# GpSimd's 512-column elementwise instructions issued as two of 256 columns each, in a fused gated cross-attention network

## What was changed

The masked keys (`keys0`, `keys1` of each narrow attention, 256 instructions in all), the minimum of L2 (`below0` to `below3`, 128) and the normed weights of L1 (`n0` to `n3`, 128) are each issued as two instructions of 256 columns, back to back in the same turn. The second one carries the signal. Data, order of turns and all other engines' programs are the same.

```diff
--- before.py
+++ after.py
@@ -1485,15 +1485,19 @@
         pool.memset(t.v_rows[:, H * (DH + 1):H * (DH + 2)], 0.0)
     pool.memset(v[:, :, DH:DH + 1], 1.0).then_inc(*t.pool.tell(p, f"{l}.ones"))
     for r in range(2):
-        pool.tensor_tensor(t.head_keys[r], t.kT[:, r:r + 1, :].to_broadcast([P, CH, S]),
-                           m.head_rows[:].rearrange("p (h o) -> p h o", o=1).to_broadcast([P, CH, S]), ALU.mult
-                           ).then_inc(*t.pool.tell(p, f"{l}.keys{r}"))
+        for k in range(0, CH, 2):
+            last = pool.tensor_tensor(t.head_keys[r][:, k:k + 2, :], t.kT[:, r:r + 1, :].to_broadcast([P, 2, S]),
+                                      m.head_rows[:, k:k + 2].rearrange("p (h o) -> p h o", o=1).to_broadcast([P, 2, S]),
+                                      ALU.mult)
+        last.then_inc(*t.pool.tell(p, f"{l}.keys{r}"))
         yield
     if l == "L2":
         for c in range(4):
             e = t.e[c % 2].rearrange("p h s -> p (h s)")
             pool.wait_ge(*t.dve.at(p, f"{l}.e{c}"))
-            pool.tensor_scalar(e, e, 0.0, None, ALU.min).then_inc(*t.pool.tell(p, f"{l}.below{c}"))
+            for k in range(0, BANK, D):
+                last = pool.tensor_scalar(e[:, k:k + D], e[:, k:k + D], 0.0, None, ALU.min)
+            last.then_inc(*t.pool.tell(p, f"{l}.below{c}"))
             yield
 
 
@@ -1516,8 +1520,10 @@
     for c in range(4):
         rc = t.tiny[:, 40 + CH * (c % 2):40 + CH * (c % 2 + 1)].rearrange("p (h o) -> p h o", o=1)
         pool.wait_ge(*t.dve.at(p, f"{l}.rc{c}"))
-        pool.tensor_tensor(t.e[c % 2], t.e[c % 2], rc.to_broadcast([P, CH, S]), ALU.mult
-                           ).then_inc(*t.pool.tell(p, f"{l}.n{c}"))
+        for k in range(0, CH, 2):
+            e = t.e[c % 2][:, k:k + 2, :]
+            last = pool.tensor_tensor(e, e, rc[:, k:k + 2, :].to_broadcast([P, 2, S]), ALU.mult)
+        last.then_inc(*t.pool.tell(p, f"{l}.n{c}"))
         yield
```

## The computation

```python
x = x + tanh(g_xattn[0]) * L0_xattn(layernorm(x), ctx_768)   # 16 heads of 16
x = x + tanh(g_ffn[0])   * L0_ffn(layernorm(x))              # ternary weights, conv over tokens
x = x + tanh(g_xattn[1]) * L1_xattn(layernorm(x), ctx_768)   # 16 heads of 64
x = x + tanh(g_ffn[1])   * L1_ffn(layernorm(x))              # 8 experts, top 1
x = x + tanh(g_xattn[2]) * L2_xattn(layernorm(x), ctx_768)   # 16 heads of 16, scores clipped
x = x + tanh(g_ffn[2])   * L2_ffn(layernorm(x))              # causal self-attention, then a gated MLP
x = x + tanh(g_xattn[3]) * L3_xattn(layernorm(x), ctx_768)   # 16 heads of 16
x = x + tanh(g_ffn[3])   * L3_ffn(layernorm(x))              # three low-rank-adapted residual blocks

# the narrow attention; L2 clips the scores to +-10000
attn = softmax(einsum('bhqd,bhkd->bhqk', q, k) * scale)
out = einsum('bhqk,bhkd->bqhd', attn, v).reshape(B, N, D) @ Wo + bo
```

## Baseline

| | |
|---|---|
| time, median of 3 | 2674.74 us (2673.25 to 2676.56) |
| profiled execution's own time | 2694.11 us |
| its span | 2692.9 us |
| TensorE matmul busy | 2484.1 us (92%) |
| TensorE weight load busy | 2026.9 us (75%) |
| VectorE busy | 1967.9 us (73%) |
| ScalarE busy | 1667.6 us (62%) |
| GpSimd busy | 1327.8 us (49%), 2117 instructions |
| granted TensorE clock, mean | 0.982 of full speed |

### Its profile

How to read it: one execution, slowest core, us unless ns; L and a number is a source line. 1 busy time by engine, 2 the same in 40 slices (tenths; PEclk the granted TensorE clock), 3 DMA queues, 4 the chain that set the end, 5 groups by cost and what they waited for, 6 DMA issues and landing times.

```text
span 2692.9 us, 66669 instructions
## 1 busy us (share of the span) xinstructions
PE 2484.1 (92%) x26500; PEld 2026.9 (75%) x26500; DVE 1967.9 (73%) x4666; ACT 1667.6 (62%) x4537; POOL 1327.8 (49%) x2117
## 2 busy tenths in 40 slices
PE   6899989898899999998899989999999989999999
PEld 4777767786677777777677777787777868788887
DVE  7778787869687786966565656667766676668998
ACT  4676767676567667765465555656566565666644
POOL 3232334242544434355664664545545464645777
PEclk9899999999899999999999999999999999999999
DMA  6000000000012221000111221100000000000010
GB/s 197 5 26 8 23 9 21 17 18 15 23 54 60 71 58 41 23 25 17 27 50 50 75 78 31 38 28 19 20 17 20 18 21 18 25 6 25 30 38 28
DMA packets 84191, 92.51 MB, mean 34 GB/s; under 512 B 15333, under 2 KB 77289, under 8 KB 83881
## 3 DMA queue, kind: packets, MB, share of 16 engines
q1 hardware_dynamic: 75432, 59.91, 7.2%
q0 software_dynamic: 8448, 28.34, 3.7%
HBM read 65.36 MB, written 22.85 MB: 33 GB/s over the span
## 4 chain that ended last, share of the span: by engine, by line
PE 48%; DVE 24%; POOL 13%; ACT 9%; issue 4%; DMA 2%; another core or an unknown queue 1%; SPq 0%; DVEq 0%; POOLq 0%; ACTq 0%
PE psum L376 12%; PE psum L369 8%; POOL big L1496 6%; PE psum L404 5%; PE psum L453 5%; DVE tiny L796 4%; PE psum L424 3%; PE psum L597 2%; PE psum L469 2%; ACT big L1310 2%; PE psum L383 2%; PE psum L397 2%; DVE big L815 2%; ACT big L1353 2%; PE psum L591 2%
## 5 line engine op out<-in xcount | busy, mean ns | idle before, releaser
L1310 ACT ACTIVATE big<-big 128x512 f32<-128x512 f32 x512 | 313.1, 630 | 211.3 <-DVE big L815 118.5
L796 DVE TENSOR_REDUCE tiny<-psum 128x8 f32<-128x1024 f32 x256 | 311.7, 1219 | 118.3 <-PE psum L453 112.1
L1471 POOL TENSOR_SCALAR tiny<-mv 128x1 f32<-128x1 f32 x224 | 56.9, 254 | 559.1 <-DVE mv L776 556.8
L424 PEld LDWEIGHTS psum<-ident,big 64*128 64x128 f32 x5120 | 208.6, 141 | 137.7 <-ACT big L1310 72.6
L424 PE MATMUL psum<-ident,big 64*128 64x64 f32 x5120 | 254.4, 232 | 62.2 <-ACT big L1310 41.5
L453 PE MATMUL psum<-head_keys,small 64*128 64x256 f32 x2048 | 286.0, 400 | 21.6 <-POOL head_keys L1488 8.0
L1488 POOL TENSOR_TENSOR head_keys<-big,head_rows 128x512 f32<-128x512 f32 x256 | 267.0, 1052 | 0.2
L815 DVE TENSOR_TENSOR big<-psum,tiny 128x512 f32<-128x512 f32 x384 | 251.3, 682 | 3.4
L1519 POOL TENSOR_TENSOR big<-big,tiny 128x512 f32<-128x512 f32 x128 | 135.1, 1061 | 233.6 <-DVE tiny L851 233.1
L1269 ACT ACTIVATE big<-psum 128x512 f32<-128x512 f32 x384 | 213.1, 600 | 59.7 <-PE psum L424 57.5
L1496 POOL TENSOR_SCALAR big<-big 128x512 f32<-128x512 f32 x128 | 190.8, 1503 | 115.2 <-DVE big L812 115.0
(11 more groups left out here) (340 smaller groups left out, 6638.1 us busy)
## 6 DMA issues: line engine op xcount, KB each, us to landing
ctxT<-in_ctxT SPq DMA_DIRECT2D x64, 128.0 KB, 2.2
after_L_xattn<-x SPq DMA_DIRECT2D x64, 128.0 KB, 1.7
mixture_out<-spare SPq DMA_DIRECT2D x46, 128.0 KB
x_in<-in_x SPq DMA_DIRECT2D x32, 128.0 KB
mixture_in<-xn SPq DMA_DIRECT2D x32, 128.0 KB, 1.7
x_in<-after_L_xattn SPq DMA_DIRECT2D x32, 128.0 KB
w_bits<-after_L_xattn SPq DMA_DIRECT2D x32, 128.0 KB, 2.2
spare<-in_L_w SPq DMA_DIRECT2D x2, 1024.0 KB, 6.4
```

The costliest lines, as they stand in the source:

```text
L424: last = pe.transpose(t.ab[:, half, at:at + P // 2], t.e[c][rows, j, :], m.ident[rows, rows])
L796: dve.tensor_reduce(top, s8, AX.X, ALU.max).then_inc(*t.dve.tell(p, f"{l}.top{r}"))
L1310: last = act.activation(flat, flat, ACT.Exp, scale=DH ** -0.5)
```

## Timing with the edit

Run time went up by 1.3%.

| | before | changed |
|---|---|---|
| time, median of 3 | 2674.74 us | 2708.99 us (2704.95 to 2710.42) |
| ratio | 1 | 1.0126, 95% interval 1.0112 to 1.0139 |
| profiled execution's own time | 2694.11 us | 2710.42 us |
| GpSimd busy | 1327.8 us | 1406.0 us, 2629 instructions |
| VectorE busy | 1967.9 us | 1947.6 us |

The changed kernel is 34 us slower. The profiled execution of before lay 19 us above its timed median, so the two spans (2692.9 and 2709.2 us) differ by less than the times do; what follows takes differences of time from the timed runs and durations from the traces.

The account below looks back on a forecast made before the run. No single engine was taken as the bound: TensorE led at 92% busy, GpSimd held 13% of the last-ending chain. Some 180 instructions at 0.18 us added 32 us, about 24 kept: 2,698 us, range 2,679 to 2,726.

Parts of the forecast that it names:

- its term for the minimum: L2's minimum on GpSimd: 107 instances on the path, each longer by 0.18 us, made 19 us.
- those for the keys and weights: Masked keys and L1's normed weights on GpSimd: about 38 instructions each on the path, 7 us each.
- The price of one more instruction: On GpSimd, 198 ns for one column less about 50 ns overlap: 0.15 to 0.2 us per added instruction.
- two adds of 256 columns: Upper bound for a split GpSimd multiply: 1,476 against 1,052 ns, 0.42 us more, at most 215 us busy time.
- The count by the chain: GpSimd instructions on the chain that ended last: 107 minima, about 38 keys and 38 weights, some 180 together.
- The discount: Across the path, parallel chains as long would absorb some of the 32 us, leaving about 24 us.
- The strongest way to the other side: L2's minimum on GpSimd: halves of 0.65 us would save 21 us, giving about 2,665 us; faster had chance 0.07.

## Afterwards

### Why the prediction was right in its direction and range, and where its steps missed

The prediction said 2,698 us, range 2,679 to 2,726, slower with a chance of 0.84. The kernel took 2,708.99 us: slower, in the range, 34 us where 24 were forecast. That the sum came near is in part luck: its term for the minimum was 8 us too small, those for the keys and weights 7 and 3 us too large, and 8 us were then taken off that should have stayed.

**The cause.** Two GpSimd instructions of 256 columns take about 0.16 us longer than one of 512, because an instruction has about 0.2 us that do not depend on its columns. That is 80.8 us more in the three split groups, and 78.2 us more on GpSimd as a whole. Most of the time lost comes from one quarter of the added instructions, the minimum of L2: with it alone split the kernel was 1.0100 (1.0085 to 1.0116) times as long, 27 us, while the weights alone cost 4 us and the keys alone, half of all added instructions, nothing (0.9999, 0.9990 to 1.0008). The minimum stands between VectorE's subtraction and ScalarE's exponential, and ScalarE's wait for it grew by 21.4 us, from 91.2 to 112.6; in the kernels that left the minimum untouched it was 92.0 to 95.8 us.

**The price of one more instruction: right.** The prediction worked it out from an operation of one column (198 ns) less an overlap, as 0.15 to 0.2 us, and GpSimd's total as 80 to 100 us. Measured were 0.153, 0.170 and 0.155 us, and 78.2 us for the engine, just below. It was also right to take two adds of 256 columns (738 ns each, 0.42 us more than one multiply of 512) for no more than an upper bound. The halves of the multiplies took 623 and 629 ns. The minimum's half took 852 ns, more than the add, but its whole instruction took 1,503 ns, so the pair is dearer by 0.17 us only. That the add is dear because it reads two full operands, as the prediction put it, no run shows. The GPSIMD Engine Reference of the Trainium skill (§3.1) puts GpSimd's higher cost down to software dispatch ahead of each instruction and a loop per element. The trace agrees with that shape, a fixed part of about 0.2 us and 1.7 to 2.5 ns a column.

**The count by the chain: near for the minimum, wrong for the keys.** The prediction read the minimum's 6% of the chain as 107 instances and took 38 each for keys and weights, which at 0.18 us made 19, 7 and 7 us. The minimum cost 27 us and the weights 4 us. Split alone, the keys cost nothing, but not because they had slack. With the key instruction left whole and followed by a single-column multiply, which gives GpSimd the same extra time (38.7 against 36.7 us), the kernel took 1.0039 (1.0026 to 1.0053) times as long, 10 us. The multiply carried the signal there, as the second half does. The split gives those 10 us back by another way, which the prediction did not have.

**The missing term: what the split gives back to VectorE.** VectorE normalises and scales rows in tensor-scalar operations of 128x256. Where one runs beside GpSimd's key instruction it ends about 0.15 us after that has ended: one instance of the scaling took 1.17 us beside a whole instruction and 0.75 us beside a half, with a median of 0.35 us over all (the normalisation's is 0.41 us). This befell VectorE at 33 of the 256 key instructions of the kernel before. With the keys alone split VectorE's busy time fell by 16.4 us, with the weights alone by 4.5 us, with the minimum alone not at all, and with all three by 20.3 us. SBUF — State Buffer of the Trainium skill ("Who interferes with whom") says that VectorE and GpSimd share a pair of ports and that, when VectorE works in a two-port mode, the instruction that issues first holds the pair to its end while the other is blocked. For GpSimd's multiplies the trace agrees with such a lock, 1.17 us against 0.75 us; for its minimum it agrees only in part, as the last section shows, and that the ports are the cause no run here shows. For the whole change the value of this term shows in the kernel with nothing split and a single-column multiply put after each of the 512 instructions, ahead of its signal: with the same busy time on GpSimd (1406.9 against 1406.0 us) it took 1.0178 times the time of before, against 1.0126 for the change. I take the 14 us between the two for what whole instructions keep VectorE from getting back; part of that may also be the slightly different place of the signal in time, so it is an upper figure.

**The discount: wrong.** The prediction took a quarter off the sum of 32 us for parallel chains that would absorb it. At the minimum nothing was absorbed: alone it cost 23 to 31 us, no less than the 21.8 us by which all 128 pairs together grew, on the path or off it. The weights did cost less (4 us) than the 7 us counted, which may be absorption or what VectorE got back; no run separates these. A longer instruction delays more than the engine that waits for its result. With nothing split and those multiplies placed behind the signals, so that no result came later by them directly, the kernel still took 1.0101 (1.0086 to 1.0117) times the time of before, 27 of the 48 us that the same multiplies cost ahead of the signal. Engines take the lanes' turns in a fixed order, so whatever GpSimd does next starts later, and what waits for that does too. VectorE's normalisation waited 96.5 us in total for GpSimd's reciprocal root in that kernel and 95.7 us in the changed one. That is more than the 80.1 us of before, but the kernels with the keys or the weights alone split, which lost 0 and 4 us, show 90.2 and 89.7 us, so only some 6 us of the growth go with the loss. That the later start carries the 27 us is therefore argued and not shown step by step.

**The strongest way to the other side** was that the minimum might run at a better rate in short instructions (0.65 us a half), and it did not happen. A half took 0.852 us, of which 201 ns are fixed and 2.54 ns go to each column: the minimum is dearer per column than the multiplies, and no better in halves.

**Open.** Why 128 minima of 0.170 us more cost 27 us (23 to 31) rather than at most 21.8, and how much of the 27 us is the later signal and how much the later start of what follows on GpSimd: the multiply behind the signal was not tried at the minimum alone. TensorE's granted clock was 0.976 in the changed kernel and 0.980 with the minimum alone split, against 0.981 and 0.985 in the two kernels that lost least, and TensorE's busy time 2496.1 and 2487.1 against 2480.5 and 2473.4 us with the same instructions. In the traces from 1,160 us on, the granted clock stood at the lower of its two levels for 22 us with the minimum alone split and for 41 us in the changed kernel, against 10 and 8 us with the keys and the weights alone split. An estimate from these: the 12 to 14 us more at half the clock cost at most 6 to 7 us, which is of the size of the missing 5. More waiting with a slightly lower clock would make a loss grow; no run here holds one of them fixed, so this is a guess and no finding.

### What to carry to other kernels

Before splitting or merging instructions, take the fixed cost from a one-column row of the same engine, and ask for each instruction separately whether another engine waits for its result: here 128 longer minima cost 27 us, and 256 longer key instructions 10 us. Then ask what runs beside it on an engine that shares something with it, because an instruction's length is also how long it can hold the other up: it was the shorter halves that brought the keys' 10 us back to nothing. Look at the busy time of engines the change doesn't touch. Be slow to discount a delay on an engine that others wait for, even when that engine is idle half of the time, as GpSimd is here: where the turns have a fixed order, the delay of the minimum was paid in full.

### What the runs showed of the hardware

- A float32 tensor-scalar of VectorE on 128x256 in SBUF that starts with a GpSimd multiply ends about 0.15 us after the multiply: 1.17 us beside 1.04 us, 0.75 us beside a half of 0.62 us, against a median of 0.35 us.
- Not every VectorE operation is held up so. In the kernel before, the reductions over PSUM took 1.22 us whether they started beside a GpSimd multiply or add of 256 or 512 columns (52 of them) or not (268), and the subtractions that read PSUM 0.68 us (88 beside one, 296 not).
- GpSimd's minimum does it in part. A normalisation that started 0.05 us after a whole minimum lasted 0.72 us, and one that started 0.43 us after it ran its plain 0.40 us wholly inside a pair of minima. In the kernel before:

```profile
1238.91 2.95 POOL L1496 TENSOR_SCALAR big<-big 128x512 f32<-128x512 f32 x2
```

```profile
1238.96 0.72 DVE L786 TENSOR_SCALAR xn<-x,mv,tiny 128x256 f32<-128x256 f32 x1
```

```profile
1831.91 2.98 POOL L1496 TENSOR_SCALAR big<-big 128x512 f32<-128x512 f32 x2 [3.63 <-DVE big L812]
```

```profile
1832.34 0.40 DVE L786 TENSOR_SCALAR xn<-x,mv,tiny 128x256 f32<-128x256 f32 x1
```

- With the minimum alone split, a start 0.05 us after a first half gave 0.50 us, and a start 0.42 us after one gave 0.59 us, with an end 0.15 us after that of the half. So some normalisations got shorter and others longer, which is why their mean (531 against 528 ns) hides the effect:

```profile
1826.58 2.54 POOL L1497 TENSOR_SCALAR big<-big 128x256 f32<-128x256 f32 x3 [3.63 <-DVE big L812]
```

```profile
1827.00 0.59 DVE L786 TENSOR_SCALAR xn<-x,mv,tiny 128x256 f32<-128x256 f32 x1
```

- GpSimd's minimum with one input costs 2.54 ns a column, its multiply for the keys, with broadcast inputs, 1.68 ns.
- GpSimd's durations overlap by 30 to 50 ns where instructions stand back to back: two halves of 623 ns cover 1.196 us (306.1 us over 256 pairs). Perfetto Trace Analysis of the Trainium skill ("GPSIMD Engine Instruction") advises timing by the start-to-start spacing rather than by the reported duration, and the trace agrees: sums of means would have put the split keys at 0.194 us more (2 x 623 - 1052), where busy time grew by 0.153 us.
